# Transposes of the probabilities as two 64-row halves of TensorE, in a causal attention and expert layer

## Chip, cores and metric

One Trainium2 chip, eight cores, one launch. The metric is the device time of the slowest core in microseconds; the kernel before takes 196.61 us (median of 3 runs, 196.27 to 197.05). The cores don't talk to each other: each has one of four batches and one half of the sixteen heads, and 512 rows of the output.

## The reference, cut

```python
# x: (4, 1024, 128), 16 heads of 64
q = einsum('bse,hde->bhsd', x, Wq) + bq        # k, v alike
scores = einsum('bhsd,bhtd->bhst', q, k) / 8
scores = where(causal, -inf, scores)
att = softmax(scores, axis=-1) / 8
z = einsum('bhst,bhtd->bhsd', att, v)
z = z.reshape(b, s, h * dh)                    # (heads, rows) read as rows, not transposed
x = layernorm(x + z @ proj)
x = layernorm(x + ffn(x))      # 16 experts, the two best by softmax gate, and a shared one
```

## The kernel before

Each core has 8 heads, worked as 4 pairs (NPAIR). A pair has 8 query tiles of 128 rows (QT), so there are 32 steps g, and two turns per step, one for each head h: 64 turns (TURNS), and 4 more until the pipeline is empty. In turn t every engine does its share of an order written out by hand:

- TensorE: the scores of turn t into ps_s (queries on partitions, up to 1024 keys; two matmuls per 512 keys, lines 503 to 507), a bf16 matmul that adds the causal mask on the last 128 keys (line 510), then the transposes of the probabilities of turn t - 4 (T_LAG, lines 513 to 526), then a third of the weighted values of an earlier pair of query tiles (lines 528 to 547, in three turns of four), then what the table M_AT puts there: projections of the next pair, values, the output projection (line 554), and so on. At the end come expert products.
- VectorE: the row maximum of turn t (line 817), its share of the copies of transposed probabilities (line 693), the reciprocal of the row sums of turn t - 1 (line 822), and the low halves of projections (line 801), normalisations (lines 830 to 838) and gate steps.
- ScalarE: its share of the copies (line 691) ahead of the exponential of turn t with its row sum (line 715), then high halves of projections (line 706) and the copies of weighted values (line 728).
- GpSimd: the normalisation of the probabilities (line 339).

A query tile i of a pair sees i + 1 key tiles, so a turn has 1 to 8 blocks of 128x128 to transpose, 288 in all. T_USES cuts them into uses of up to four blocks; use u fills bank u % 2 of ps_t (two banks of 512 columns), ScalarE copies the even uses into pt and VectorE the odd ones, and TensorE waits before use u for the copy of use u - 2 (line 521, semaphores evac_act and evac_dve). The weighted values wait for both (lines 533 and 534), and so does the first expert product that takes a bank of ps_t (lines 619 and 620). The exponentials wait for the transposes of three steps before (line 714), since probs is a ring of three.

The weights of a matmul here are its first operand: for a transpose a block of probabilities (128 query rows, 128 key columns), with the identity as what is fed. Scores of the first four query tiles of the first pair are made from 64 rows (line 500); the weighted values write 64 partitions per head (line 542), two heads beside each other. All other matmuls take the whole array, but for two small transposes with 32 columns (line 575).

Of the kernel before, what the change touches and what calls it, by code (L numbers as in the profile page):

```python
# [25 lines left out]
P = 128  # L26
BANK = 512
B, S, E = 4, 1024, 128
H, DH = 16, 64
# [5 lines left out]
QT = S // P  # L35
STEPS = NPAIR * QT
# [11 lines left out]

RING = 3
DIRECT = QT // 2  # L50
T_LAG = 4
V_LAG = 8
V_PARTS = 3
LAST_TURN = TURNS + T_LAG
WGU_STEPS = [STEPS - QT + k for k in (-1, 0, 0, 1, 2, 3, 4, 5, 6)]
# [13 lines left out]
        V_AT.setdefault(min(4 * _gm + V_LAG + _part, TURNS + 1), []).append((_gm, _part))  # L69


T_USES = [(g, h, k0, min(k0 + 4, g % QT + 1)) for g in range(STEPS) for h in range(2) for k0 in range(0, g % QT + 1, 4)]
T_OF = {}
for _u, (_g, _h, _k0, _k1) in enumerate(T_USES):
    T_OF.setdefault((_g, _h), []).append(_u)


M_USES = [("qk", 0, j) for j in range(4)]
# [16 lines left out]
M_OF = {use: i for i, use in enumerate(M_USES)}  # L95
# [11 lines left out]
def at_least(engine, semaphore, value):  # L107

    if value > 0:
        engine.wait_ge(semaphore, value)  # L110
# [8 lines left out]
def layer(nc, d, out):  # L119
    with ExitStack() as ctx:  # L120
        def sb(name, shape, dt=F32):
            return ctx.enter_context(nc.sbuf_tensor(name, shape, dt))
# [32 lines left out]
        qk = sb("qk", [P, 2, 2, S], F32R)  # L155
# [4 lines left out]
        probs = sb("probs", [P, 2, RING, S])  # L160
# [46 lines left out]
        ps_t = ps("ps_t", [P, 2, BANK])  # L207
# [15 lines left out]
        m_filled, m_hi, m_freed = sem("m_filled"), sem("m_hi"), sem("m_freed")  # L223
# [5 lines left out]
        t_done, evac_act, evac_dve = sem("t_done"), sem("evac_act"), sem("evac_dve")  # L229
        pv_done, z_done, z_moved = sem("pv_done"), sem("z_done"), sem("z_moved")  # L230
# [42 lines left out]
        with nc.Block() as block:  # L273
# [166 lines left out]
            def _(pe):  # L440
# [42 lines left out]
                def scores(g, h):  # L483
# [29 lines left out]
                def transposes(g, h):  # L513

                    pe.wait_ge(probs_done, 2 * g + h + 1)
                    for u in T_OF[g, h]:
                        if u < 2:

                            pe.wait_ge(m_freed, M_OF["qk", 0, 3] + 1)

                        at_least(pe, evac_act if u % 2 == 0 else evac_dve, u // 2)
                        _, _, k0, k1 = T_USES[u]
                        for kt in range(k0, k1):
                            last = nc.tensor.transpose(ps_t[:, u % 2, (kt - k0) * P:(kt - k0 + 1) * P],  # L524
                                                       probs[:, h, g % RING, kt * P:(kt + 1) * P], ident[:, :])
                        last.then_inc(t_done, 1)

                def weighted_values(gm, part):

                    n, m = divmod(gm, MT)  # L530
                    if part == 0:
                        copied = T_OF[n * QT + 2 * m + 1, 1][-1] // 2 + 1
                        pe.wait_ge(evac_act, copied)
                        pe.wait_ge(evac_dve, copied)
                        if n == 0:
                            pe.wait_ge(m_freed, M_OF["v", QT - 1] + 1)
                        at_least(pe, z_done, gm)
                    for kt in range(part * (2 * m + 2) // V_PARTS, (part + 1) * (2 * m + 2) // V_PARTS):
                        i0 = max(kt - 2 * m, 0)
                        for h in range(2):  # L540
                            cols = slice(n * P + h * DH, n * P + (h + 1) * DH)
                            last = nc.tensor.matmul(ps_z[h * DH:(h + 1) * DH, i0 * P:2 * P],  # L542
                                                    v[:, kt, cols],
                                                    pt[:, h, gm % 2, kt, i0:2, :].rearrange("p i q -> p (i q)"),
                                                    start=kt == 0, stop=kt == 2 * m + 1)
                    if part == V_PARTS - 1:
                        last.then_inc(pv_done, 1)
# [66 lines left out]
                def down(c, k, tiles=range(TT)):  # L614
                    if k == 0:
                        pe.wait_ge(su_done, c * NT + 1)
                        if c == 0:

                            pe.wait_ge(evac_act, len(T_USES) // 2)
                            pe.wait_ge(evac_dve, len(T_USES) // 2)  # L620
                            pe.wait_ge(late_in, 16 * 4)
                        else:

                            pe.wait_ge(res_done, TT)
                    else:
                        pe.wait_ge(hid_done, c * ROUTED + k)
                    for t in tiles:
                        last = nc.tensor.matmul(down_bank(t), hid[c][:, HIDDEN[k], t * P:(t + 1) * P],  # L628
                                                wd[:, HIDDEN[k], :], start=k == 0, stop=k == NT - 1)
                        if k == NT - 1:  # L630
                            last.then_inc(down_done, 1)
# [45 lines left out]

            def copy_probs(engine, is_act, g, h):

                for u in T_OF[g, h]:  # L680
                    if (u % 2 == 0) != is_act:
                        continue
                    _, _, k0, k1 = T_USES[u]
                    gm, i = divmod(g, 2)
                    engine.wait_ge(t_done, u + 1)

                    at_least(engine, pv_done, gm - 1)
                    dst = pt[:, h, gm % 2, k0:k1, i, :]
                    src = ps_t[:, u % 2, 0:(k1 - k0) * P].rearrange("p (k q) -> p k q", q=P)
                    if is_act:  # L690
                        nc.scalar.copy(dst, src).then_inc(evac_act, 1)  # L691
                    else:
                        nc.vector.tensor_copy(dst, src).then_inc(evac_dve, 1)  # L693

            @block.scalar
            def _(act):
# [12 lines left out]
                def exponentials(g, h):  # L709
                    w = (g % QT + 1) * P  # L710
                    act.wait_ge(max_done, 2 * g + h + 1)
                    if g >= RING:

                        act.wait_ge(t_done, T_OF[g - RING, h][-1] + 1)
                    nc.scalar.activation(probs[:, h, g % RING, 0:w], score_cols(g, h), ACT.Exp,  # L715
                                         bias=negmax[:, h, g % RING:g % RING + 1],
                                         accum_out=rowsum[:, h, g % RING:g % RING + 1]).then_inc(exp_done, 1)
# [347 lines left out]
```

## Time and profile before

| | |
|---|---|
| median of 3 runs | 196.61 us (196.27 to 197.05) |
| the profiled execution | 197.04 us |
| its span, slowest core | 195.5 us (cores 192.9 to 195.5) |
| TensorE matmuls / weight loads busy | 179.8 / 130.5 us |
| VectorE, ScalarE, GpSimd busy | 119.6, 106.5, 81.5 us |
| transposes of probabilities | 288, 42.8 us busy in all, 275 ns mean |
| copies of them, ScalarE / VectorE | 48 and 48, 25.6 and 23.3 us |

The attention loop lies between about 15 and 161 us, each of the middle pairs takes 34.6 us, and the experts follow. A recorded matmul is longer than its share of the engine, since matmuls are pipelined: how far two starts are apart says what one costs. A line of the timeline merges neighbours of one kind: its length runs from the first start to the last end.

### The profile page before, as it was taken

To read this page: it belongs to the slowest core of one execution; us is meant where nothing else is said; L and a number is where in the kernel's file an instruction comes from. 1 tells how busy PE (TensorE), PEld (TensorE's weight loads), DVE (VectorE), ACT (ScalarE), POOL (GpSimd) and SP (SyncE) were. 2 spreads that over 40 slices of the span, in tenths; PEclk is the share of its full clock that TensorE was granted. 3 is DMA by queue.
4 is the path that set the end of the run, shared out by engine and by line. 5 is a ranking of instruction groups with operands and counts; after the bars stand their busy time and mean duration, and the time that the engine had idled before them with its cause. 6 is when DMAs were issued, how large, how long until landed. Compare 5 with 4: busy or idle time off the path is not lost.

```text
span 195.5 us, 4504 instructions; the slowest of 8 cores (192.9 to 195.5 us)
## 1 busy us (share of the span) xinstructions
PE 179.8 (92%) x1228; PEld 130.5 (67%) x1228; DVE 119.6 (61%) x316; ACT 106.5 (54%) x244; POOL 81.5 (42%) x121
## 2 busy tenths in 40 slices
PE   6299999999999999999999999989998999988780
PEld 2166667767756776775677677657765879988570
DVE  0359877857555766745576685656785335626773
ACT  0534447877556757756576785556576624425300
POOL 6392523544352544513243455987588000000033
PEclk9999999999999999999999999999999999999999
DMA  4978992680862780086179007713000004000010
GB/s 103 280 218 193 222 192 76 126 196 5 184 142 63 168 202 3 0 160 167 48 167 218 4 0 147 179 33 78 5 0 0 3 0 107 5 0 0 0 30 27
DMA packets 18583, 18.32 MB, mean 94 GB/s; under 512 B 9984, under 2 KB 11904, under 8 KB 18560
## 3 DMA queue, kind: packets, MB, share of 16 engines
q1 hardware_dynamic: 18272, 17.77, 39.1%
q10 hardware_dynamic: 288, 0.27, 0.7%
q8 instruction: 11, 0.18, 0.4%
q14 instruction: 12, 0.10, 0.3%
HBM read 4.14 MB, written 0.26 MB: 23 GB/s over the span
## 4 chain that ended last, share of the span: by engine, by line
PE 82%; issue 5%; DVE 5%; DMA 2%; ACT 2%; POOL 2%; POOLq 0%; SPq 0%; DVEq 0%; ACTq 0%
PE ps_s L506 20%; PE ps_z L542 19%; PE ps_t L524 16%; PE ps_s L444 8%; PE ps_m L444 6%; PE ps_m L554 4%; PE ps_s L510 3%; DMA raw<-xT 2%; PE ps_z L444 1%; POOL rstd L414 1%; PE ps_s L460 1%; PE ps_t L628 1%; PE ps_t L460 1%; DVE probs L915 1%; ACT bv L746 1%
## 5 line engine op out<-in xcount | busy, mean ns | idle before, releaser
L339 POOL TENSOR_SCALAR probs<-probs,rinv 128x128 f32<-128x128 f32 (+7 forms) x64 | 47.7, 746 | 66.6 <-DVE rinv L822 66.6
L817 DVE TENSOR_REDUCE negmax<-ps_s 128x1 f32<-128x128 f32 (+7 forms) x64 | 48.4, 755 | 33.1 <-PE ps_s L510 32.8
L715 ACT ACTIVATE probs<-ps_s,negmax 128x128 f32<-128x128 f32 (+7 forms) x64 | 47.6, 744 | 24.2 <-DVE negmax L817 23.5
L506 PE MATMUL ps_s<-k,q 128*128 128x512 f32 (+3 forms) x176 | 45.4, 368 | 0.9 <-ACT probs L715 0.7
L524 PE MATMUL ps_t<-ident,probs 128*128 128x128 f32 x288 | 42.8, 275 | 0.8 <-ACT pt L691 0.5
L542 PE MATMUL ps_z<-pt,v 128*64 128x256 f32 (+1 forms) x320 | 40.2, 371 | 0.6 <-DVE pt L693 0.4
L506 PEld LDWEIGHTS ps_s<-k,q 128*128 128x128 f32 x176 | 28.5, 189 | 14.2 <-issue 11.4
L691 ACT COPY pt<-ps_t 128x512 f32<-128x512 f32 (+3 forms) x48 | 25.6, 533 | 22.7 <-PE ps_t L524 22.5
L524 PEld LDWEIGHTS ps_t<-ident,probs 128*128 128x128 f32 x288 | 30.9, 141 | 2.0 <-issue 1.5
L693 DVE COPY pt<-ps_t 128x128 f32<-128x128 f32 (+3 forms) x48 | 23.3, 485 | 8.4 <-PE ps_t L524 8.3
L542 PEld LDWEIGHTS ps_z<-pt,v 128*64 128x64 f32 x320 | 19.9, 136 | 12.4 <-issue 6.8
L411 POOL TENSOR_TENSOR veps<-mv,epst 128x1 f32<-128x1 f32 x8 | 1.5, 190 | 37.2 <-DVE mv L834 19.2
L444 PE MATMUL ps_s<-xn,split 128*128 128x256 f32 x108 | 15.3, 288 | 0.6 <-DVE probs L915 0.6
L444 PE MATMUL ps_m<-split 128*128 128x512 f32 x48 | 15.1, 423 | 0.0
L510 PE MATMUL ps_s<-maskb,identb 128*128 128x128 bf16 x64 | 14.7, 230 | 0.0
L444 PEld LDWEIGHTS ps_s<-xn,split 128*128 128x128 f32 x108 | 13.6, 188 | 1.2 <-issue 1.1
L510 PEld LDWEIGHTS ps_s<-maskb,identb 128*128 128x128 bf16 x64 | 6.1, 96 | 10.6 <-issue 9.1
L715 ACT ACTIVATION_READ_ACCUMULATOR probs<-ps_s,negmax 128x1 f32 x64 | 12.5, 195 | 0.0
L822 DVE RECIPROCAL rinv<-rowsum 128x1 f32<-128x1 f32 x64 | 9.8, 153 | 0.0
L444 PEld LDWEIGHTS ps_m<-split 128*128 128x128 f32 x48 | 7.8, 190 | 1.8 <-issue 1.2
L728 ACT COPY zt<-ps_z 128x256 f32<-128x256 f32 x16 | 5.9, 366 | 4.2 <-PE ps_z L542 3.8
L554 PE MATMUL ps_m<-pw,zs 128*128 128x128 f32 x64 | 7.9, 276 | 0.0
(120 smaller groups left out, 183.3 us busy)
## 6 DMA issues: line engine op xcount, KB each, us to landing
q<-qk SPq DMA_DIRECT2D x28, 256.0 KB, 4.1
k<-qk SPq DMA_DIRECT2D x32, 128.0 KB, 3.8
zs<-zt SPq DMA_DIRECT2D x16, 128.0 KB, 2.4
raw<-w_gate_up SPq DMA_DIRECT2D x2, 512.0 KB, 6.0
pw<-proj SPq DMA_DIRECT2D x1, 512.0 KB, 8.5
wd<-w_down SPq DMA_DIRECT2D x1, 512.0 KB, 8.1
raw<-w_qk SPq DMA_DIRECT2D x1, 384.0 KB, 6.6
raw<-xT ACTq DMA_DIRECT2D x1, 256.0 KB, 4.4
```

Of the source, the lines that this page charges most:

```text
L339: nc.gpsimd.tensor_scalar(row, row, rinv[:, h, g % RING:g % RING + 1], SCALE, ALU.mult, ALU.mult).then_inc(probs_done, 1)
L444: last = nc.tensor.matmul(bank, a[x], b[y], start=i == 0, stop=i == 2 and not open_end)
L506: nc.tensor.matmul(score_cols(g, h)[:, c0:c1], q2[n % 2][:, h, i, tile], k2[n % 2][:, h, c0:c1], start=i == 0, stop=i == 1 and c1 < w)
L510: nc.tensor.matmul(score_cols(g, h)[:, w - P:w], identb[:, :], maskb[:, :], start=False, stop=True).then_inc(scores_done, 1)
L524: last = nc.tensor.transpose(ps_t[:, u % 2, (kt - k0) * P:(kt - k0 + 1) * P], probs[:, h, g % RING, kt * P:(kt + 1) * P], ident[:, :])
L542: last = nc.tensor.matmul(ps_z[h * DH:(h + 1) * DH, i0 * P:2 * P], v[:, kt, cols], pt[:, h, gm % 2, kt, i0:2, :].rearrange("p i q -> p (i ...
L554: last = nc.tensor.matmul(ps_m[:, 0:E], zs[:, q].rearrange("p h r -> p (h r)"), pw[:, q, :], start=q == 0, stop=q == HP - 1)
L691: nc.scalar.copy(dst, src).then_inc(evac_act, 1)
L693: nc.vector.tensor_copy(dst, src).then_inc(evac_dve, 1)
L715: nc.scalar.activation(probs[:, h, g % RING, 0:w], score_cols(g, h), ACT.Exp, bias=negmax[:, h, g % RING:g % RING + 1], accum_out=rowsum[: ...
L817: nc.vector.tensor_reduce(negmax[:, h, g % RING:g % RING + 1], score_cols(g, h), AX.X, ALU.max, negate=True).then_inc(max_done, 1)
L822: nc.vector.reciprocal(rinv[:, h, g % RING:g % RING + 1], rowsum[:, h, g % RING:g % RING + 1]).then_inc(rinv_done, 1)
```

## The change

The transposes of a block are done as two: the upper 64 query rows with the identity's upper corner, the lower 64 with its lower corner. The upper half's results go to bank 0 of ps_t, the lower half's to bank 1, 64 columns per block. A use is now a whole turn's blocks (5 to 8 of them, for the query tiles from the fifth on), or both heads' blocks at once, done in the second head's turn (for the first four query tiles, 2 to 8 blocks). There are 48 uses in all where there were 96. After each, ScalarE copies bank 0 and VectorE bank 1, and TensorE waits before each use for both copies of the one before. Scores, masks and weighted values stay as they are.

```diff
+HALF = QT // 2
...
-T_USES = [(g, h, k0, min(k0 + 4, g % QT + 1)) for g in range(STEPS) for h in range(2) for k0 in range(0, g % QT + 1, 4)]
+T_USES = []
 T_OF = {}
...
+for _g in range(STEPS):
+    for _h in range(2):
+        if _g % QT >= HALF or _h == 1:
+            T_USES.append((_g, [_h] if _g % QT >= HALF else [0, 1]))
+        T_OF[_g, _h] = len(T_USES) - (_g % QT >= HALF or _h == 1)
+T_AT = {(_g, _heads[-1]): _u for _u, (_g, _heads) in enumerate(T_USES)}
...
                     pe.wait_ge(probs_done, 2 * g + h + 1)
-                    for u in T_OF[g, h]:
...
-                        at_least(pe, evac_act if u % 2 == 0 else evac_dve, u // 2)
-                        _, _, k0, k1 = T_USES[u]
-                        for kt in range(k0, k1):
-                            last = nc.tensor.transpose(ps_t[:, u % 2, (kt - k0) * P:(kt - k0 + 1) * P],
-                                                       probs[:, h, g % RING, kt * P:(kt + 1) * P], ident[:, :])
-                        last.then_inc(t_done, 1)
+                    if (g, h) not in T_AT:
+                        return
+                    u = T_AT[g, h]
...
+                    at_least(pe, evac_act, u)
+                    at_least(pe, evac_dve, u)
+                    at = 0
+                    for head in T_USES[u][1]:
+                        for kt in range(g % QT + 1):
+                            for half in range(2):
+                                rows = slice(half * DH, (half + 1) * DH)
+                                last = nc.tensor.transpose(ps_t[:, half, at:at + DH],
+                                                           probs[rows, head, g % RING, kt * P:(kt + 1) * P],
+                                                           ident[rows, rows])
+                            at += DH
+                    last.then_inc(t_done, 1)
...
             def copy_probs(engine, is_act, g, h):
...
+                u = T_AT[g, h]
+                heads = T_USES[u][1]
+                gm, i = divmod(g, 2)
+                keys, half = g % QT + 1, 0 if is_act else 1
+                engine.wait_ge(t_done, u + 1)
+
+                at_least(engine, pv_done, gm - 1)
+                dst = pt[:, heads[0]:h + 1, gm % 2, 0:keys, i, half * DH:(half + 1) * DH]
+                src = ps_t[:, half, 0:len(heads) * keys * DH].rearrange("p (h k q) -> p h k q", k=keys, q=DH)
```

The weighted values, the first expert product in ps_t and the exponentials wait for the new counts of the same semaphores.

## Rows read from the trace of the kernel before

**Rows 1.** The page: busy time of TensorE, and its granted clock in 40 slices.

```profile
PE 179.8 (92%) x1228; PEld 130.5 (67%) x1228; DVE 119.6 (61%) x316; ACT 106.5 (54%) x244; POOL 81.5 (42%) x121
...
PEclk9999999999999999999999999999999999999999
```

**Rows 2.** The page: the chain that ended last, shares of the span by line.

```profile
PE ps_s L506 20%; PE ps_z L542 19%; PE ps_t L524 16%; PE ps_s L444 8%; PE ps_m L444 6%; PE ps_m L554 4%; PE ps_s L510 3%; DMA raw<-xT 2%; PE ps_z L444 1%; POOL rstd L414 1%; PE ps_s L460 1%; PE ps_t L628 1%; PE ps_t L460 1%; DVE probs L915 1%; ACT bv L746 1%
```

**Rows 3.** Groups of matmuls by form: names, shapes, count | busy us, mean ns | idle.

```profile
L524 PE MATMUL ps_t<-ident,probs 128*128 128x128 f32 x288 | 42.8, 275 | 0.8 <-ACT pt L691 0.5
```

**Rows 4.** Groups of weight loads by form, the same columns.

```profile
L524 PEld LDWEIGHTS ps_t<-ident,probs 128*128 128x128 f32 x288 | 30.9, 141 | 2.0 <-issue 1.5
...
L542 PEld LDWEIGHTS ps_z<-pt,v 128*64 128x64 f32 x320 | 19.9, 136 | 12.4 <-issue 6.8
...
L554 PEld LDWEIGHTS ps_m<-pw,zs 128*128 128x128 f32 x64 | 7.5, 192 | 0.0
```

**Rows 5.** Timeline of TensorE: start us, length us, what, count.

```profile
52.28 1.04 PE L524 MATMUL ps_t<-ident,probs 128*128 128x128 f32 x8
...
65.36 0.23 PE L510 MATMUL ps_s<-maskb,identb 128*128 128x128 bf16 x1
65.43 0.61 PE L524 MATMUL ps_t<-ident,probs 128*128 128x128 f32 x4
65.96 0.44 PE L542 MATMUL ps_z<-pt,v 128*64 128x128 f32 x4
66.33 0.97 PE L506 MATMUL ps_s<-k,q 128*128 128x512 f32 x4
```

**Rows 6.** Chain in order of time: start us, us on the chain, what.

```profile
67.82 1.79 PE ps_m L554 x16
```

**Rows 7.** Timelines of matmuls and of weight loads, the transposes with 32 columns.

```profile
182.35 0.38 PE L575 MATMUL ps_m<-ident,cc 128*32 128x128 f32 x2 [1.00 <-DVE cc L908]
...
182.46 0.30 PEld L444 LDWEIGHTS ps_s<-xn,split 128*128 128x128 f32 x2
```

**Rows 8.** Timeline of TensorE, early scores made of 64 rows.

```profile
22.59 0.94 PE L444 MATMUL ps_m<-split 128*128 128x512 f32 x3
23.36 0.86 PE L444 MATMUL ps_z<-split 128*128 128x512 f32 x3
24.16 0.96 PE L444 MATMUL ps_s<-qk 64*128 64x512 f32 x3
25.05 0.23 PE L510 MATMUL ps_s<-maskb,identb 128*128 128x128 bf16 x1
```

**Rows 9.** Timeline of VectorE, last turns of the second pair.

```profile
75.83 1.23 DVE L817 TENSOR_REDUCE negmax<-ps_s 128x1 f32<-128x1024 f32 x1 [1.64 <-PE ps_s L510]
76.97 0.42 DVE L693 COPY pt<-ps_t 128x256 f32<-128x256 f32 x1
...
78.02 0.73 DVE L838 TENSOR_SCALAR x<-x1pre,mv,rstd 128x128 f32<-128x128 f32 x1
78.67 1.21 DVE L817 TENSOR_REDUCE negmax<-ps_s 128x1 f32<-128x1024 f32 x1
```

**Rows 10.** Timeline of TensorE and ScalarE in the same turns.

```profile
78.22 0.83 PE L524 MATMUL ps_t<-ident,probs 128*128 128x128 f32 x6
...
80.80 1.08 PE L542 MATMUL ps_z<-pt,v 128*64 128x256 f32 x8
...
81.70 0.58 ACT L691 COPY pt<-ps_t 128x512 f32<-128x512 f32 x1
...
82.43 0.95 PE L524 MATMUL ps_t<-ident,probs 128*128 128x128 f32 x7
```

**Rows 11.** Groups of VectorE by form: the copies of 384 columns.

```profile
L693 DVE COPY pt<-ps_t 128x384 f32<-128x384 f32 x12 | 6.7, 555 | 4.2 <-PE ps_t L524 4.2
```

**Rows 12.** Timeline of VectorE and TensorE at the end of the last pair.

```profile
146.99 1.23 DVE L817 TENSOR_REDUCE negmax<-ps_s 128x1 f32<-128x1024 f32 x1 [0.59 <-PE ps_s L510]
...
148.20 1.01 PE L524 MATMUL ps_t<-ident,probs 128*128 128x128 f32 x7 [0.55 <-ACT pt L691]
...
158.03 1.30 PE L542 MATMUL ps_z<-pt,v 128*64 128x256 f32 x10 [0.41 <-DVE pt L693]
```

More of the change, by code:

```diff
@@ L69 @@
         V_AT.setdefault(min(4 * _gm + V_LAG + _part, TURNS + 1), []).append((_gm, _part))
-T_USES = [(g, h, k0, min(k0 + 4, g % QT + 1)) for g in range(STEPS) for h in range(2) for k0 in range(0, g % QT + 1, 4)]
+T_USES = []
 T_OF = {}
-for _u, (_g, _h, _k0, _k1) in enumerate(T_USES):
-    T_OF.setdefault((_g, _h), []).append(_u)
+for _g in range(STEPS):
[4 more added lines that the diff above has]
+T_AT = {(_g, _heads[-1]): _u for _u, (_g, _heads) in enumerate(T_USES)}
 M_USES = [("qk", 0, j) for j in range(4)]
@@ L515, in transposes @@
                     pe.wait_ge(probs_done, 2 * g + h + 1)
-                    for u in T_OF[g, h]:
-                        if u < 2:
-                            pe.wait_ge(m_freed, M_OF["qk", 0, 3] + 1)
-                        at_least(pe, evac_act if u % 2 == 0 else evac_dve, u // 2)
-                        _, _, k0, k1 = T_USES[u]
-                        for kt in range(k0, k1):
-                            last = nc.tensor.transpose(ps_t[:, u % 2, (kt - k0) * P:(kt - k0 + 1) * P],
-                                                       probs[:, h, g % RING, kt * P:(kt + 1) * P], ident[:, :])
-                        last.then_inc(t_done, 1)
+                    if (g, h) not in T_AT:
+                        return
+                    u = T_AT[g, h]
+                    if u == 0:
+                        pe.wait_ge(m_freed, M_OF["qk", 0, 3] + 1)
+                    at_least(pe, evac_act, u)
[10 more added lines that the diff above has]
+                    last.then_inc(t_done, 1)
                 def weighted_values(gm, part):
@@ L531, in weighted_values @@
                     if part == 0:
-                        copied = T_OF[n * QT + 2 * m + 1, 1][-1] // 2 + 1
+                        copied = T_OF[n * QT + 2 * m + 1, 1] + 1
                         pe.wait_ge(evac_act, copied)
@@ L617, in down @@
                         if c == 0:
-                            pe.wait_ge(evac_act, len(T_USES) // 2)
-                            pe.wait_ge(evac_dve, len(T_USES) // 2)
+                            pe.wait_ge(evac_act, len(T_USES))
+                            pe.wait_ge(evac_dve, len(T_USES))
                             pe.wait_ge(late_in, 16 * 4)
@@ L678, in copy_probs @@
             def copy_probs(engine, is_act, g, h):
[L680 to L693, printed above, removed]
+                if (g, h) not in T_AT:
+                    return
+                u = T_AT[g, h]
[6 more added lines that the diff above has]
+                src = ps_t[:, half, 0:len(heads) * keys * DH].rearrange("p (h k q) -> p h k q", k=keys, q=DH)
+                if is_act:
+                    nc.scalar.copy(dst, src).then_inc(evac_act, 1)
+                else:
+                    nc.vector.tensor_copy(dst, src).then_inc(evac_dve, 1)
             @block.scalar
@@ L712, in exponentials @@
                     if g >= RING:
-                        act.wait_ge(t_done, T_OF[g - RING, h][-1] + 1)
+                        act.wait_ge(t_done, T_OF[g - RING, h] + 1)
                     nc.scalar.activation(probs[:, h, g % RING, 0:w], score_cols(g, h), ACT.Exp,
```

## Prediction, made before the changed kernel was run

> **What bounds the kernel now.** I read the page first. TensorE's matmuls are busy 92% of the span at a granted clock of ten tenths in every slice, which is its 2.4 GHz level [rows 1], and the chain that ended last runs mostly over TensorE: scores, weighted values and transposes are 20%, 19% and 16% of it [rows 2]. So TensorE sets the time of the attention loop, and the transposes of the probabilities are its third item. What 92% does not say is which part of a transpose occupies the engine, nor how much room VectorE and ScalarE leave behind it. For the first I read the groups by form, matmuls and weight loads apart, and then the timeline of TensorE; for the second the timelines of VectorE and of all engines around the widest score tiles.
>
> A transpose is recorded with 275 ns [rows 3], but most of that is its way through the array. Eight in a row take 1.04 us [rows 5], so one costs TensorE (1.04 - 0.275) / 7 = 0.109 us, and 288 of them 31.5 us. Is that the feeding of its 128 columns, or the load of its weights? The load of a 64-column weight is recorded with 136 ns and of a 128-column one in f32 with 192 ns [rows 4]: 56 ns for 64 columns over a fixed 80. The transpose's load, 141 ns, is then about 61 ns long, and the 109 ns must be its feed. Two rows say that load and feed overlap on the same rows of the array. The f32 matmuls of line 554 need 192 - 80 = 112 ns to load and are 1.79 / 16 = 0.112 us apart [rows 6], with their feed inside it. And two transposes with a weight of only 32 columns take 0.38 us together [rows 7]; less the recorded length of one, 0.275 less little, they are 0.11 us apart too, although there is a quarter to load. So the feed is 0.109 us and the load lies under it.
>
> **The change part by part.** (1) Each 128x128 transpose becomes two with 64 rows: a load of 128 columns on 64 rows (about 61 ns, since the number of columns stays) and a feed of 64 columns, half of 0.109, so 0.055 us. If the two halves run side by side, a block costs the longer of the two: 0.061 us. If they don't, it costs 2 x 0.055 = 0.11 (feeds one after another) to 2 x 0.061 = 0.122 us (loads one after another). No row of before has two row tiles in flight at once. The nearest is the weighted values, which lie on two column tiles: from the first of four matmuls of 128 columns to the scores behind them are 0.37 us [rows 5]. With a load of 0.056 and the change of mode (0.09, below) 0.22 us are left for four feeds of 0.109, so two run at a time. I take side by side, 0.061, as these too are tiles of one array with banks or partitions of their own. Saved: 288 x (0.109 - 0.061) = 13.8 us. Bounds: 0 less 3.7 us lost, up to 288 x (0.109 - 0.055) = 15.6 us.
>
> (2) The transposes now stand in another tiling than the mask matmul before them and the projections behind them. What such a step costs is in the trace. Behind four transposes, the first weighted value (64 columns) starts 0.53 us after the first of them [rows 5]; their feeds are 4 x 0.109 = 0.44, so 0.09 us pass before its load can start. The other witness: from the first of three score products of 64 rows (512 columns) to the mask behind them are 0.89 us, from the first of three such products in whole tiles to the next of their kind 0.77 us [rows 8], 0.12 us more. The Trainium skill says so too (TensorEngine Tiling (Array Packing), Key Properties): changing the tiling mode, as against the tile, drains TensorE; the trace agrees, with the 0.09 us above. This is the rule that speaks against the change.
> Into the transposes: now the first starts 0.07 us after the mask matmul [rows 5], its load hidden. After: the mask's feed (half a transpose's, 0.055), the drain 0.09, the exposed load 0.061, together 0.21 us, so 0.14 us more, 48 times = 6.7 us.
> Out of them: into the weighted values the mode changed before as well, so 40 of the transposes' turns paid already and pay no more. Of the 48 new uses 30 have weighted values behind them in their turn and 18 a projection, scores or an expert product in whole tiles. For these 18 the drain (0.09) and a load of 112 ns, hidden before, are new: 0.20 us each = 3.6 us. One row speaks against a drain: the two transposes with 32 columns start at 182.35 and, 0.11 later, 182.46, and a load of whole width is on its way at 182.46 [rows 7], so not every narrow instruction changes the mode. I hold to the others, as 64-row matmuls do pay [rows 8].
>
> (3) The copies out of PSUM. There were 48 on ScalarE and 48 on VectorE, in two banks by turns; there are again 48 and 48, but each use fills both banks and waits for both copies of the one before. Of a use with 6 key blocks VectorE copied 256 columns (2 blocks), now 384: 0.56 [rows 11] for 0.42 us [rows 9]. Behind the waiting transposes on TensorE's queue stand the weighted values and the next scores. In narrow turns nothing is late. At the widest it is. From the maximum of the pair's fifteenth turn on, VectorE works without a gap: maximum 1.23, copy 0.42, a reciprocal and the low part of a projection, first normalisation 0.73, maximum 1.21 [rows 9], and a copy. With 0.14 us more in the first copy, the second maximum starts at 78.81 for 78.67 and ends at 80.02; the copy of 384 columns starts 0.09 before that end (as 76.97 against 77.06) and ends at 80.49; with 0.15 us to TensorE (as from a ScalarE copy, 81.70 + 0.58, to 82.43 [rows 10]) the next transposes start at 80.64. Before, only their second half waited for that copy. Seven pairs then end at 80.64 + 0.43 + 0.05 = 81.12, and the weighted values start at 81.21 for 80.80 [rows 10]. The next transposes wait today for a late ScalarE copy until 82.43 [rows 10]; after, they come at about 82.72 by TensorE's own work and end when the old ones did. So from that maximum to there nothing is won, where the sum has 26 blocks x 0.048 less 4 x 0.14 less 0.20 = 0.49 us. This is so at two of the four ends of a head pair. At the first (no low part, no normalisation there) the same working loses 0.2. At the last, the transposes that started at 148.20 behind a ScalarE copy have to wait for maximum and copy on VectorE: 146.99 + 1.23 - 0.09 + 0.56 + 0.15 = 148.84 [rows 12], 0.64 us later, of which the quicker pairs hide little: 0.6. Together 0.5 + 0.5 + 0.2 + 0.6 = 1.8 us. The last eight blocks are under the copy for which TensorE waits before 158.03 [rows 12]; what they win (0.38) and pay in changes (0.34) cancels, so I leave them in the sum.
>
> (4) With one answer each: the merged uses (both heads at once for the first four query tiles) delay head 0 by one turn, hidden since the weighted values only start after head 1; ScalarE's copies become shorter on the whole; TensorE's wait on both semaphores is one queue instruction more, issued while the scores stream; twice as many instructions of transposes is 576 more on its queue, hidden as long as the queue runs ahead.
>
> **Sum.** -13.8 + 6.7 + 3.6 + 1.8 = -1.7 us. The profiled execution took 197.04 us (span 195.5), 0.4 over the median of the runs, 196.61. On its own time that is 195.3, on the median 194.9 us.
>
> **Rivals.**
> A. The halves don't run side by side, on one port or one write path. For it: no row shows two row tiles at once. Against: column tiles do. A block costs 0.11 to 0.122 us, so -13.8 becomes +0.3 to +3.7, plus 10.3 of changes, and TensorE's surplus hides the copies: 207 to 210.6 us. Slower. It decides from 0.073 us a block on, where 288 x (0.109 - 0.073) equals the changes. The Trainium skill (TensorE: Matmul & The Clock Gate, The mechanism) says that a weight load overlaps a running matmul only where their row groups differ; by that a tile would pay load and feed in turn, 0.116 us a block, and this case would be the one. The trace disagrees for whole tiles, where a load of 112 ns and a feed of as much fit in 0.112 us [rows 6].
> B. Half of it: about 0.085 us a block. -6.9 + 10.3 + 0.5: 200.5 us, slower.
> C. The copies bind in all wide turns, not at the pairs' ends only: 8 of the 12 uses of a pair lose 0.15 to 0.3 us, 5 to 9 us in place of 1.8. For it: the single use in flight. Against: in the turn before the worst one the copy would be ready at 75.83 + 1.23 - 0.09 + 0.56 + 0.15 = 77.68 [rows 9, 11], and the next transposes start at 78.22 [rows 10]. 198 to 202 us.
> D. These transposes don't drain, like those of 32 columns: -13.8 us and none of the 10.3, with stalls of some 4 us as TensorE runs further ahead: about 187 us.
> E. The main case with smaller gains: 0.066 us a block gives 196.3, no change to be measured.
>
> **How the numbers follow.** Side by side as in the sum: 0.62, its own range 192.3 to 197.5 (0.055 to 0.070 us a block, stalls 0.8 to 3). A 0.15, B 0.08, C 0.10, D 0.05. A measurement of this kernel tells about 0.5% (1 us). Faster by more: 0.42 of the main case and D, 0.47. Within: 0.15 of the main case, 0.01 of C, 0.16. Slower: 0.05 of the main case, A, B and most of C, 0.37. The range takes the main case, B, C and the quicker end no further than 191: 191.0 to 203.0 leaves out A and D.
>
> **What would show it.** Side by side: matmuls of the halves with starts a few ns apart in the timeline, and 16 of them (8 blocks) within 0.5 us plus the recorded length. The drain: first transpose 0.2 us after the mask. The stalls: an idle row of the transposes released by VectorE's copy, a few us at most, at the widest turns. The transposes' share of the chain should fall from 16% to some 12%. I am wrong if the starts of a pair lie 50 ns or more apart (A), if the first transpose follows the mask by 0.07 us (D), or if VectorE's copy is a releaser in nearly all wide turns (C).

## The result, and the profile after

| | before | changed | changed, again | changed, +100 instructions |
|---|---|---|---|---|
| median, us | 196.61 | 197.86 | 199.08 | 197.18 |
| ratio to the kernel before in the same comparison | 1 | 1.0073 | 1.0121 | 0.9968 |
| its 95% interval | | 1.0038 to 1.0107 | 1.0077 to 1.0165 | 0.9933 to 1.0004 |
| first mask to last mask, profiled execution, median core | 131.8 | 130.5 | 130.4 | 130.5 |
| last mask to last weighted value | 14.9 | 15.4 | 15.4 | 15.5 |
| issue to landing of the last move of z | 2.4 | 4.0 to 5.0 | 3.9 to 5.1 | 2.4 |

The changed kernel takes 197.86 us for 196.61, some 0.7% more, where the forecast was 194.9, some 0.9% less. The time lies within the range of 191 to 203 us; the direction was wrong. (Ratios leave disturbed executions out, medians do not, so the two can differ a little. The last two columns are experiments, told below.)

The page after: busy time and granted clock, the instruction queue, the chain by engine and by line, and two groups.

```profile
PE 175.4 (89%) x1516; PEld 126.2 (64%) x1516; DVE 121.2 (62%) x316; ACT 103.2 (53%) x244; POOL 81.4 (42%) x121
...
PEclk9999999999999999999999999999999999699997
...
q8 instruction: 13, 0.21, 0.5%
...
PE 57%; DMA 10%; issue 9%; DVE 8%; SPq 8%; ACT 4%; POOL 1%; DVEq 0%; POOLq 0%; ACTq 0%
PE ps_s L511 15%; PE ps_z L554 15%; PE ps_t L534 9%; DMA k<-qk 5%; PE ps_m L566 5%; SPq L302 4%; SPq L304 3%; PE ps_s L449 3%; PE ps_m L449 3%; DMA zs<-zt 3%; PE ps_t L640 2%; DVE negmax L830 2%; DMA raw<-w_qk 2%; DVE qk L814 2%; PE ps_s L515 2%
...
L534 PE MATMUL ps_t<-ident,probs 64*128 64x64 f32 x576 | 28.2, 230 | 3.5 <-DVE pt L706 3.3
...
L566 PE MATMUL ps_m<-pw,zs 128*128 128x128 f32 x64 | 9.5, 309 | 2.4 <-DMA zs<-zt 2.4
```

TensorE is busy for 175.4 us instead of 179.8 [rows 1]. The transposes have 9% of the chain for 16% [rows 2], but the two shares can't be set side by side: two waits of TensorE for a move of k, 0.15 and 0.24 us long, lead this chain back over the queue of moves for some stretches, so that TensorE has 57% of it where it had 82%. They now carry 3.3 us of idle time ended by VectorE's copy, where their only releaser of note was ScalarE's copy with 0.5 us [rows 3]. One more thing in the chain was not in it before, with 3%: the move `zs<-zt`, for which the output projection waits 2.4 us.

The timeline of TensorE on the slowest core: a merged use (four blocks of each head) and a wide one (five blocks) with what lies around them, then a use that waits.

```profile
63.23 0.95 PE L511 MATMUL ps_s<-k,q 128*128 128x512 f32 x4 [0.34 <-ACT probs L728]
64.02 0.23 PE L515 MATMUL ps_s<-maskb,identb 128*128 128x128 bf16 x1
64.18 0.71 PE L534 MATMUL ps_t<-ident,probs 64*128 64x64 f32 x16
64.83 2.05 PE L566 MATMUL ps_m<-pw,zs 128*128 128x128 f32 x16
66.64 1.05 PE L511 MATMUL ps_s<-k,q 128*128 128x512 f32 x4
67.53 0.23 PE L515 MATMUL ps_s<-maskb,identb 128*128 128x128 bf16 x1
67.69 0.53 PE L534 MATMUL ps_t<-ident,probs 64*128 64x64 f32 x10
68.15 0.65 PE L554 MATMUL ps_z<-pt,v 128*64 128x256 f32 x4
...
76.77 0.23 PE L515 MATMUL ps_s<-maskb,identb 128*128 128x128 bf16 x1
77.71 0.65 PE L534 MATMUL ps_t<-ident,probs 64*128 64x64 f32 x14 [0.71 <-DVE pt L706]
```

Eight blocks take 0.71 us in all, for 1.04 in [rows 5], although they are sixteen matmuls. Apart from the recorded length of the last, 0.22, that is 0.49: the single records show the two halves of a block 3 to 5 ns apart and the next pair 0.062 us later (0.115 for the first step). The halves do run side by side. The price is there as well: a use starts 0.16 us after its mask (64.18 less 64.02), not 0.07.

The waits of TensorE, same core, those of this change and of the end.

```profile
PE ps_t L534 <- DVE pt L706: 3.3, 4, 1.2
PE ps_m L566 <- DMA zs<-zt: 2.4, 1, 2.4
...
PE ps_s L511 <- ACT probs L728: 1.0, 2, 0.7
...
PE ps_z L554 <- DVE pt L706: 0.2, 1, 0.2
```

**Where the time went.** Cut at the masks, the cores of a kernel agree to 0.2 us before and to 0.4 after. On the median core, first mask to last: 1.3 us less. Last mask to the last weighted value: 0.55 more. From there to the end: 1.8 more (1.5 to 3.8 by core). -1.3 + 0.55 + 1.8 = 1.1 us. The medians of the runs are 1.25 apart; they are times of the slowest core, and the first mask comes at 12.0 to 14.8 us on the cores of both kernels, so a closer agreement is not to be had. The last term lies where the kernel has nothing to do with transposes. After the last weighted values four moves bring z from zt to zs, and the projection waits for the fourth: 1.7 of the 1.8 us are this wait. Here is the queue view of core 4 before and of core 0 after, each from the issue of the first to the landing of the last (queue, kind: packets, MB, share of 16 engines).

```profile
core 4 of [0, 1, 2, 3, 4, 5, 6, 7], span 193.8 us
...
q1 hardware_dynamic: 2112, 0.52, 45.0%
```
```profile
core 0 of [0, 1, 2, 3, 4, 5, 6, 7], span 194.7 us
...
q1 hardware_dynamic: 2112, 0.52, 31.7%
q8 instruction: 1, 0.02, 1.0%
```

The same 2112 packets take 160.47 to 164.89 us before and 159.40 to 165.82 after. In between lies one packet of another queue: 16 KB of instructions. The page has 13 of these in place of 11, one for some 220 to 235 recorded matmuls and loads, and the change adds 576 of those (x1516 for x1228 matmuls, and as many loads). The packet itself takes 0.9 to 2.1 us on the eight cores. On core 4 before, the nearest fetch came at 165.46, behind the landing; after, it comes at 163.6 on cores 0 and 4 alike. On core 4, all packets of the four moves but 33 have started by 162.87. The fetch takes from 163.61 to 164.53, and the first of the 33 starts at 164.52; most take 26 to 56 ns, where packets of their 256 bytes took 15 to 18. On every core 33 to 41 packets start only at the end of the fetch. A move has 528 packets, 33 for each of sixteen DMA engines, so I take them for the share of the engine that the fetch holds (and, where there are more, for what it had left of the third move); the trace doesn't name the engines. The Trainium skill (Runtime: NRT & Kernel Launch, Instruction fetch mechanics) says that instructions come in blocks of 16 KiB, 256 at a time, and that the cost of crossing to the next is mostly hidden. The size agrees with the row above (0.21 MB in 13). The waits say that it is hidden or nearly so for the twelve others; what this one costs is what the experiments are about.

### The profile page after: what moved, and what is told of

It is laid out like the page before. It is cut to its first block, busy times and chain, and to the rows that moved or that the text cites. A ratio compares the mean times of both kernels' runs of the same rounds, so it can differ in the third digit from the quotient of the medians.

```text
span 196.0 us, 5079 instructions; the slowest of 8 cores (194.0 to 196.0 us)
## 1 busy us (share of the span) xinstructions
PE 175.4 (89%) x1516; PEld 126.2 (64%) x1516; DVE 121.2 (62%) x316; ACT 103.2 (53%) x244; POOL 81.4 (42%) x121
## 4 chain that ended last, share of the span: by engine, by line
PE 57%; DMA 10%; issue 9%; DVE 8%; SPq 8%; ACT 4%; POOL 1%; DVEq 0%; POOLq 0%; ACTq 0%
PE ps_s L511 15%; PE ps_z L554 15%; PE ps_t L534 9%; DMA k<-qk 5%; PE ps_m L566 5%; SPq L302 4%; SPq L304 3%; PE ps_s L449 3%; PE ps_m L449 3%; DMA zs<-zt 3%; PE ps_t L640 2%; DVE negmax L830 2%; DMA raw<-w_qk 2%; DVE qk L814 2%; PE ps_s L515 2%
## 5 line engine op out<-in xcount | busy, mean ns | idle before, releaser
L728 ACT ACTIVATE probs<-ps_s,negmax 128x128 f32<-128x128 f32 (+7 forms) x64 | 47.6, 744 | 29.9 <-DVE negmax L830 29.2
L511 PEld LDWEIGHTS ps_s<-k,q 128*128 128x128 f32 x176 | 28.3, 189 | 15.4 <-issue 12.5
L704 ACT COPY pt<-ps_t 128x384 f32<-128x384 f32 (+5 forms) x48 | 23.0, 479 | 22.2 <-PE ps_t L534 22.2
L534 PE MATMUL ps_t<-ident,probs 64*128 64x64 f32 x576 | 28.2, 230 | 3.5 <-DVE pt L706 3.3
L706 DVE COPY pt<-ps_t 128x384 f32<-128x384 f32 (+5 forms) x48 | 26.4, 550 | 6.3 <-PE ps_t L534 6.1
L534 PEld LDWEIGHTS ps_t<-ident,probs 64*128 64x128 f32 x576 | 21.8, 138 | 7.2 <-issue 4.4
L449 PE MATMUL ps_m<-split 128*128 128x512 f32 x48 | 15.4, 428 | 0.0
L449 PEld LDWEIGHTS ps_s<-xn,split 128*128 128x128 f32 x108 | 13.5, 188 | 1.4 <-issue 1.2
L566 PE MATMUL ps_m<-pw,zs 128*128 128x128 f32 x64 | 9.5, 309 | 2.4 <-DMA zs<-zt 2.4
L566 PEld LDWEIGHTS ps_m<-pw,zs 128*128 128x128 f32 x64 | 8.6, 217 | 2.7 <-issue 2.5
```

Source lines behind the costliest of these rows:

```text
L449: last = nc.tensor.matmul(bank, a[x], b[y], start=i == 0, stop=i == 2 and not open_end)
L511: nc.tensor.matmul(score_cols(g, h)[:, c0:c1], q2[n % 2][:, h, i, tile], k2[n % 2][:, h, c0:c1], start=i == 0, stop=i == 1 and c1 < w)
L534: last = nc.tensor.transpose(ps_t[:, half, at:at + DH], probs[rows, head, g % RING, kt * P:(kt + 1) * P], ident[rows, rows])
L566: last = nc.tensor.matmul(ps_m[:, 0:E], zs[:, q].rearrange("p h r -> p (h r)"), pw[:, q, :], start=q == 0, stop=q == HP - 1)
```

## Experiments

**The changed kernel again**, beside the padded ones of the next lines.

> The changed kernel once more, beside the three others. Theory (fetch): some 197.9 us; in its trace an instruction fetch of 16 KB on queue 8 lies between 158.8 and 163.5 us, and the last of the four moves of weighted values (zs<-zt) before the final output projection lands 4 to 5 us after its issue, where 2.4 is usual. Rival (chance): the late landing was an accident of the one profiled execution and is gone here.

Measured: 199.08 us, 1.0121 (1.0077 to 1.0165), some 1 us over what was expected. A fetch within the last move on all eight cores (at 162.0 to 165.3 us, as the cores also start later), that move 3.9 to 5.1 us, the loop 130.3 to 130.5 us. The loss is real, and it is not one execution's.

**A hundred more instructions at the start.** The warm-up multiplies zeros before the first data are there. Cut into more and shorter matmuls it takes as long and moves each later fetch.

```diff
-WARM_UP = 8
+WARM_UP = 58
+WARM_COLS = 70
...
-                        nc.tensor.matmul(ps_z[:, :], zeros[:, 0:P], zeros[:, :], start=True, stop=True)
+                        nc.tensor.matmul(ps_z[:, 0:WARM_COLS], zeros[:, 0:P], zeros[:, 0:WARM_COLS], start=True, stop=True)
```

> The changed kernel with a warm-up of 58 matmuls of 70 columns in place of 8 of 512: 50 matmuls and 50 loads more on TensorE's queue at the start, in which it waits for input anyway. Everything behind them is as it was. Theory (fetch): TensorE's instructions come in 256 at a time, so each fetch falls 100 instructions earlier in the rest of the program; the one that lay in the final move of weighted values then lies near 157 us, before the move is issued; the last move lands in 2.4 us, the tail gets 2.0 us shorter, about 195.9 us. Rival (the halves themselves, or the memories, slow the last move): nothing changes, 197.9 us. Rival (the tail's 2 us come from a lower clock): the move still lands late.

> The kernel before with a warm-up of 58 matmuls of 70 columns: 100 instructions more ahead. The control for the two others: the fetch falls at about 2397, before the last move is issued, so theory and rivals alike expect no change, 196.6 us, if the longer warm-up costs nothing by itself. If it costs something, the same has to be taken off in the padded changed kernel.

> The kernel before with a warm-up of 28 matmuls of 146 columns in place of 8 of 512: 40 instructions more ahead of everything. Its fetch lay some 6 to 40 instructions behind the end of the last move (2497 instructions issued, move from 2417 to 2491). Theory (fetch): it now lies inside, at about 2457, the last move lands 2 us late and the kernel takes about 198.6 us, without a single transpose changed. Rivals: unchanged, 196.6 us.

Measured: changed kernel with 100 more, 197.18 us, 0.9968 (0.9933 to 1.0004). The fetch comes at 156.1 to 157.4, ahead of the moves; the last of these takes 2.40 to 2.42 us on all cores; from the last mask to the end are 49.5 us where the changed kernel had 50.9 to 53.2. The four moves and the projection behind them, changed and changed with 100 more (matmuls: ns min/median/max; moves: issue durations, then issue to landing):

```profile
core 4 of [0, 1, 2, 3, 4, 5, 6, 7], span 196.0 us
...
L566 PE MATMUL ps_m<-pw,zs x12: 275/421/422, 165.9 to 168.0; 128*128 128x128 f32 x12
L326 SPq DMA_DIRECT2D zs<-zt x4: 590/647/661, 158.8 to 160.8; - x4
...
DMA to landing us min/median/max: 2.4/2.5/5.0
```
```profile
core 4 of [0, 1, 2, 3, 4, 5, 6, 7], span 192.9 us
...
L567 PE MATMUL ps_m<-pw,zs x6: 275/275/347, 164.3 to 164.9; 128*128 128x128 f32 x6
L327 SPq DMA_DIRECT2D zs<-zt x4: 590/647/663, 159.5 to 161.5; - x4
...
DMA to landing us min/median/max: 2.4/2.4/2.4
```

So the late landing is the fetch's: 1.7 us of waiting on the median core, and 2 to 3 us in the times of the runs (1.0073 and 1.0121 against 0.9968). The change without it is worth -1.3 + 0.6 = -0.7 us, or -0.6 from the first mask to the end on the median core. Kernel before with 100 more: 197.39, 1.0026 (0.9996 to 1.0057), moves of 2.4 us, so the instructions themselves cost 0.6% at the most, and save nothing.

The rival of a lower clock has a share too, but on few cores. From the first matmul of the output projection to the end, six cores of the changed kernel take 28.8 us where the kernel before has 28.7. Cores 4 and 5, which are the slowest, take 30.0 and 29.9. Core 4 and then core 0 in the same stretch (length, busy us and instructions of PE, PEld, DVE, ACT and POOL, then granted clock):

```profile
core 4 of [0, 1, 2, 3, 4, 5, 6, 7], span 196.0 us
...
166.40:169.80 3.40, 3.40 (x18) 3.40 (x18) 0.29 (x1) 0.00 (x0) 0.00 (x0) 0.50 0.00 0
```
```profile
core 0 of [0, 1, 2, 3, 4, 5, 6, 7], span 194.7 us
...
166.40:169.80 3.40, 3.40 (x33) 3.40 (x32) 1.03 (x4) 0.00 (x0) 0.15 (x1) 1.00 0.01 2
```

On core 4 the clock is at its 1.2 GHz level there, the stretch that the 6 in the page's clock row stands for, behind the wait of 2.4 us; it costs 1.3 us more. In the second comparison core 1 shows the same behind 2.1 us (29.9 us to the end), while cores 0 and 4 of that execution waited 2.5 and 2.4 us and kept the full clock. None of the executions with moves of 2.4 us shows such a stretch there. So this share, too, hangs on the wait, but doesn't come with it each time.

Kernel before with 40 more (28 matmuls of 146 columns): 197.47, 1.0008 (0.9974 to 1.0042). Here the fetch was to meet the move and didn't; it came at 166.3 to 168.3, behind the landing, so the run says nothing for or against. The place of a fetch does not shift one for one with the instructions ahead of it.

**Aimed better: 60 and 72 more in the kernel before** (38 matmuls of 108 columns, 44 of 93).

> The kernel before with 60 more TensorE instructions in the warm-up (38 matmuls of 108 columns for 8 of 512, the same columns). An instruction fetch of 16 KB falls 81 recorded instructions after the issue of the last four moves of z into zs in the kernel before (just behind their landing), 99 after it with 40 more, 58 ahead of it with 100 more. Theory (a fetch that falls between the issue of these moves and their landing holds the last back by 1.5 to 2.7 us): if the fetch comes 35 to 78 instructions after the issue, the last move takes 4 to 5 us and the run 198.5 to 199.5 us; if not, 2.4 us and 196.5 to 197.5. Rival (the moves are slow in the changed kernel for a reason of its own, such as who reads or writes zt): 2.4 us whatever the fetch does.

> The same with 72 more TensorE instructions (44 matmuls of 93 columns). The fetch should come a dozen instructions earlier than with 60. Same theory and rival: with the fetch 35 to 78 instructions after the issue of the last moves, 4 to 5 us for the last of them; otherwise, and by the rival always, 2.4 us.

Measured: 197.68 and 197.17 us, one execution each. In one execution some cores have the fetch among the moves and some don't, which makes a better comparison than the one planned. With 60: cores 0, 1, 4 and 5 within, and from the last mask to the end 49.3, 49.5, 49.6 and 49.8 us; cores 2, 3, 6 and 7 behind the landing, and 48.9 on all four. With 72: cores 0, 2, 3, 6, 7 within, 49.1 to 49.4; cores 1, 4, 5 ahead of the moves, 48.9. The moves on a core of either kind, with 60 (issue durations, then issue to landing):

```profile
core 4 of [0, 1, 2, 3, 4, 5, 6, 7], span 195.5 us
...
L322 SPq DMA_DIRECT2D zs<-zt x4: 590/636/1584, 161.3 to 164.2; - x4
...
DMA to landing us min/median/max: 2.4/3.1/3.5
```
```profile
core 6 of [0, 1, 2, 3, 4, 5, 6, 7], span 193.5 us
...
L322 SPq DMA_DIRECT2D zs<-zt x4: 590/654/664, 160.2 to 162.2; - x4
...
DMA to landing us min/median/max: 2.4/2.4/2.4
```

The expected size was not met: 0.2 to 0.9 us, not 1.5 to 2.7. The fetch came early, at the first moves (162.3 on core 4). On core 4 it held the first three by up to 1.1 us and the issue of the fourth by about 0.9, but the fourth then ran free. What a fetch costs depends on where in the transfer it falls; the last one has nothing behind it to hide in. The rival, a slowness of the changed kernel's own, is out: the unchanged kernel has it on the cores where a fetch falls within, and only there, though in the smaller size.

**Do halves of different rows have to alternate?**

```diff
-                        for kt in range(g % QT + 1):
-                            for half in range(2):
-                                rows = slice(half * DH, (half + 1) * DH)
+                        for half in range(2):
+                            rows = slice(half * DH, (half + 1) * DH)
+                            for kt in range(g % QT + 1):
```

> The changed kernel with one edit: in a use, all upper halves of the blocks come first, then all lower halves; instructions, banks and copies are the same in number and size. Theory (two halves cost 62 ns a block because a matmul on one set of rows runs beside a matmul on the other): a half must now wait for its like, so a block costs two feeds one after another, 0.11 us, or two loads one after another, 0.122 us; 288 blocks x 0.048 to 0.060 us = 14 to 17 us slower than the changed kernel, less what the longer transposes take off the waits for copies (up to 3 us): 209 to 215 us, and starts of halves some 55 to 60 ns apart one by one. Rival (the halves are cheap because each is short, whoever its neighbour is): no difference, 196.5 to 199 us.

Measured: 203.82 us in one execution, under the 209 that was expected at least. Core 0, the first wide uses, 5 to 8 blocks:

```profile
36.04 0.64 PE L535 MATMUL ps_t<-ident,probs 64*128 64x64 f32 x10
...
40.63 0.76 PE L535 MATMUL ps_t<-ident,probs 64*128 64x64 f32 x12
...
45.33 0.86 PE L535 MATMUL ps_t<-ident,probs 64*128 64x64 f32 x14
...
49.91 1.01 PE L535 MATMUL ps_t<-ident,probs 64*128 64x64 f32 x16
```

Eight blocks take 1.01 us, not 0.71, and single records show why it isn't 1.2: four starts alone, a pair 7 ns apart, one start alone, two pairs 3 to 4 ns apart, then five alone, each some 0.06 us behind the one before (0.111 at first). In the program's order only the last upper half and the first lower one could make a pair. So the first lower halves must start while the last three upper ones are still to come (the records don't name the half; this is worked out from the count), and three blocks of each wide use are side by side whatever the order. A use of k blocks has k - 3 steps more than with alternating halves: 2, 3, 4 and 5 more, eight uses of each, 112 x 0.06 = 6.7 us. Most narrow uses, with no more than four of a kind behind each other, take as long as before (0.24 to 0.25 us from the first to the last start of 8 halves). From first mask to end the median core needs 186.8 us for 181.8, 5.1 more; 1.1 of the difference to 6.7 is that TensorE idles less for VectorE's copies (2.2 us for 3.3). The time of 203.8, 6 over the changed kernel's, is near 6.7 by luck: the slowest core had besides a stretch at the 1.2 GHz level (29.6 to 33.0 us) and waits of 1.5 us for a move of k. The theory holds, since without a neighbour on the other rows a half costs 0.06 us and a block 0.12; the size was off, as it left out that TensorE looks ahead. Here too one core, number 3, had its fetch ahead of the moves, and 2.4 us for the last of them; on the other seven it was 3.9 to 4.4.

**Halves only where they pay.** The four narrow query tiles of a pair go back to whole transposes, a head and a bank at a time.

```diff
-        if _g % QT >= HALF or _h == 1:
-            T_USES.append((_g, [_h] if _g % QT >= HALF else [0, 1]))
+        T_AT[_g, _h] = len(T_USES)
+        T_USES.append([0, 1] if _g % QT >= HALF else [_h])
...
+                    for kt in range(g % QT + 1):
+                        if g % QT < HALF:
+                            last = nc.tensor.transpose(ps_t[:, h, kt * P:(kt + 1) * P],
+                                                       probs[:, h, g % RING, kt * P:(kt + 1) * P], ident[:, :])
```

> Halves only for the four wide query tiles of each pair (5 to 8 blocks a turn); the four narrow ones keep whole-array transposes, one head a turn and one bank per head, so the two heads are not merged. Theory by the sum of the prediction: a pair saves 52 x 0.048 = 2.5 us and pays 8 x 0.14 + 2 x 0.2 = 1.5 us, some -3.9 us in all; the waits for VectorE's copy at the ends of the pairs stay (1.8 us), the wait of the scores for an exponential two turns back, which came in the changed kernel behind a turn without transposes (0.25 to 0.45 us a pair), goes. 194.5 to 195.5 us if no instruction fetch meets the last moves of z, 2 us more if one does. Rival (the narrow turns' merging is what pays, and the wide turns lose all they win to waits): the attention loop as long as before or longer, 196.5 us or more with the last moves at 2.4 us.

Measured: 195.32 us, 0.9907 (0.9875 to 0.9940), loop 129.6 us, moves of 2.4 us. The narrow uses were no gain. Mask to mask, core 0, us (turn, before, changed with 100 more, wide only):

```
20   1.84  1.63  1.88
21   2.30  2.45  2.30
22   2.19  1.97  2.20
23   1.63  2.00  1.62
24   1.29  0.93  1.30
25   1.90  2.19  1.90
26   1.78  1.74  1.78
27   3.11  3.51  3.11
28   2.23  2.12  2.13
```

Turns 20 to 27 are those of a middle pair's narrow tiles: 16.04 us before, 16.42 changed, 16.09 wide only. Over the four pairs the narrow tiles cost the changed kernel 0.7 us (core 0, padded, against before). Part of it is turn 26: it has no transposes in the changed kernel and should have been 0.44 us shorter, as the like turns of the first and the last pair are. It isn't, since its scores wait for the exponential of two turns before, the 0.34 us in the timeline above; ScalarE starts that one at 62.21, released by its maximum. I take it that a quicker TensorE doesn't hasten it. Turn 28, a wide use, keeps its 0.10 us in both.

**Move one piece of VectorE's work.** Between the two widest maxima at a pair's end lies the normalisation of the pair before. It goes two turns further down; with halves in the wide tiles only, then in the changed kernel with 100 more instructions, then in the kernel before.

```diff
-                    if turn - 3 in OUT_TURN:
-                        first_norm(OUT_TURN.index(turn - 3))
+                    for n, out_turn in enumerate(OUT_TURN):
+                        if turn == out_turn + (3 if n == NPAIR - 2 else 5):
+                            first_norm(n)
```

> The kernel with halves in the wide query tiles only, and VectorE's first normalisation of the first two head pairs two turns later, so that it no longer lies between the two widest maxima of the next pair, where TensorE idles 0.7 us for VectorE's copy. Theory (that copy sets the time there, as in the prediction's part 3): the copy comes up to 0.65 us sooner and the boundary gets back what it gave up in the kernel with wide halves only, 2.83 us for 2.34 in the turn with the next one 2.17 for 2.65: 0.3 to 0.6 us at each of two boundaries, 0.6 to 1.2 us in all, 194.2 to 194.8 us where the kernel without the move has 195.3. Rival (another wait comes right behind, of ScalarE's copy or of the projection's halves): no gain, 195.1 to 195.5.

> The changed kernel with 100 more TensorE instructions in its warm-up (as in the run that took the fetch out of the last moves, 197.18 us) and the same move of the first normalisation. Theory: as above, 0.6 to 1.2 us less than without the move, 196.0 to 196.6 us. Rival: no gain, 197.0 to 197.4.

> The kernel before, with nothing but the move of VectorE's first normalisation of the first two head pairs two turns later. It tells whether the 0.85 us that the move gave in the kernels with halves is owed to the halves or would have been there without them. Theory (only a use that waits for both copies suffers from VectorE's late copy; before, the second half of the transposes waits for it and the first half goes ahead): the turn of 2.34 us at the two boundaries stays or loses at most 0.1, 0 to 0.2 us in all, 196.7 to 197.0 us where the kernel before has 196.9. Rival (the late copy cost the kernel before as much): 0.7 to 0.9 us less, 196.0 to 196.2 us.

Measured: 194.89 us, 0.9874 (0.9824 to 0.9925); 195.18, 0.9919 (0.9885 to 0.9953); 196.54, 0.9984 (0.9958 to 1.0010). In both kernels with halves the move takes 0.42 to 0.44 us from each of two turns (2.83 to 2.39), 0.85 in all, and the wait for the copy at the first of them falls from 0.71 or 0.73 to 0.29 us. The medians of the runs fall less with wide halves (195.32 to 194.89), and the ratios by 0.3 and 0.5%, about half the width of their intervals, so the move's gain rests on the traces. 195.18 is under the 196.0 to 196.6 expected from the median of 197.18; by the ratios the step is some 1.0 us, as expected. The waits of TensorE on core 0, wide only, and then with the move, with its timeline:

```profile
PE ps_t L533 <- DVE pt L705: 3.6, 5, 1.2
```
```profile
PE ps_t L533 <- DVE pt L705: 2.7, 5, 1.2
```
```profile
77.29 0.23 PE L514 MATMUL ps_s<-maskb,identb 128*128 128x128 bf16 x1
77.81 0.65 PE L533 MATMUL ps_t<-ident,probs 64*128 64x64 f32 x14 [0.29 <-DVE pt L705]
```

In the kernel before the move gives 0.12 us at the first turn and 0.05 at the next, 0.35 in all: more than the 0 to 0.2 expected, well under the rival's 0.7 to 0.9. So VectorE's chain cost the kernel before a little, and about 0.5 us of the 0.85 is what the double wait had added. Halves in the wide tiles with the normalisation moved has the lowest median here, 1.3% under the kernel before.

## Why the prediction was wrong, step by step

- **Part 1, side by side: right.** 0.061 forecast, 0.062 measured, halves 3 to 5 ns apart. 288 x (0.109 - 0.062) = -13.5 us for -13.8. Rivals A and B are out. By the rule of the Trainium skill that stands in rival A (TensorE: Matmul & The Clock Gate, The mechanism), halves on the same rows would pay load and feed in turn; where they followed each other, in the experiment, a half took 0.062 us, about its load alone, and the trace disagrees.
- **Part 2, into the transposes: right.** 0.16 for 0.066 from mask to first half, and the first step 0.053 longer than the rest: 0.147 us forecast as 0.14, 48 times, 7.1 for 6.7. Rival D is out. **Out of them:** 0.20 was too much. To a projection the start is 0.152 us behind the last half, where it was 0.028 behind the last transpose (a step that a block already pays for with 0.062 now, 0.109 then): 0.17 us more, ten times. To the output projection 0.09 more, three times. With 0.17 for the five others: 2.8 us for 3.6.
- **Part 3, waits: undersized.** Idle time of TensorE for copies and exponentials was 1.6 us on core 0 before (0.5, 0.4, 0.7) and is 4.8 in the changed kernel with 100 more (3.6, 0.2, 1.0), 4.5 on core 4 of the changed kernel. Forecast was 1.8 more, it is 2.9 to 3.2. Rival C is out too: a copy of VectorE ended four idle times of the transposes, not one in nearly every wide turn. The two middle boundaries came as told, to the place and the releaser [rows 9, 10]: the transposes of 77.71 wait 0.71 us for a copy of VectorE behind the second maximum. What I missed: of the last two uses of eight blocks the first is not under cover, but waits 0.72 us for a copy at 151.15, and the last pair's end gives up 0.55 us in all; and in part 4 I let the merged uses pass at nothing, looking only at what comes too late for the weighted values. They cost, and in one pair their empty turn can't be used, as the scores then wait for ScalarE.
- **The sum so far:** -13.5 + 7.1 + 2.8 + 2.9 = -0.7 us for -1.7. The fetch-free run has -0.6 in its trace and 0.9968 as its ratio (0.9933 to 1.0004). That alone would have been a small gain or none, instead of the 0.9% forecast.
- **Part 4, "576 more instructions, hidden as long as the queue runs ahead": this step failed.** It costs 1.7 us on the median core and 2 to 3 us in the time of the slowest, and it turns the sign. I asked whether TensorE's queue would run dry, which it did not. I did not ask what brings the instructions: two more fetches of 16 KB, and each of the thirteen at another place than before, over DMA engines that the kernel's own moves use. The loop has waits for moves of 0.2 us in all, on seven of the eight cores (0.4 on core 4), where the kernel before has none; the fetch at 163.6 meets the one move for which TensorE waits with nothing else to do. None of the rivals had it.

What the prediction says of the chain, 16% to some 12%, can't be judged, as the two chains run over different things. Its "ten tenths in every slice" are nines in [rows 1], which stand for nine tenths or more; the core's mean was 1.00.

What stays open: why a fetch's place does not shift one for one with the instructions ahead of it, and with it how to foretell which move it meets; why on core 4 nothing of the move starts between 162.87 and the fetch's own start at 163.61; why the clock fell behind the wait on three of sixteen cores and not on the others; and how much of the end's 0.55 us could be had back by another order of VectorE's last turns, which was not tried.

## What to carry to other kernels

Small matmuls that run side by side nearly halve their cost (0.109 to 0.062 us a block), yet each visit to another tiling costs 0.15 us going in and up to 0.17 coming out, so group them: by these prices a visit pays from 4 blocks where the tiling changes behind it anyway, and from 7 where it doesn't. When a use takes both banks and waits for two engines, it inherits the later one's whole chain; look at what that engine does just ahead of its copy, and move what can wait. And when an edit changes the number of instructions, list the instruction fetches beside the moves that nothing hides: two or three microseconds, either way, can be an accident of where one of them falls, and a pair of versions that differ by a few idle instructions tells it from the edit's own worth.

## What the runs showed of the hardware that was not expected

- An instruction fetch, one packet of 16 KB that takes 0.9 to 2.1 us, delays a move of 128 KB in small packets by up to 2.7 us (2.4 to 5.1), more than its own length. In the kernel before, where it falls on the earlier ones of four moves, it costs 0.2 to 0.9 us.
- Matmuls on different halves of the rows need not be neighbours in the program: three pairs out of eight started 3 to 7 ns apart although all eight uppers stood ahead of the first lower.
- Behind a wait for z of 2.0 to 2.4 us the granted clock stood at its 1.2 GHz level for a stretch on three of the sixteen cores of two executions, and the way from the output projection to the end took 29.9 to 30.0 us there for 28.8: an exposed wait can cost more than itself.
